# Two softmax attention stages of a four-layer kernel: one pass per batch against one stream over all batches

**Profile.** The page is one execution under the profiler, slowest core; times in us unless marked ns, Lnnn a source line. Parts: engine busy times, 40 slices in busy tenths (PEclk is TensorE's granted clock), DMA queues, the critical chain, the costliest instruction groups (busy, mean ns, idle before and its releaser), DMA issues. The chain is left out here.

```text
span 3077.3 us, 38451 instructions
## 1 busy us (share of the span) xinstructions
PE 2205.5 (72%) x14604; PEld 1479.0 (48%) x14604; DVE 1753.1 (57%) x3576; ACT 759.5 (25%) x1587; POOL 97.6 (3%) x308
## 2 busy tenths in 40 slices
PE   5667664883888889544462996975789787778847
PEld 5656542562444444343352655861334333465536
DVE  2332346346666665453336535566998989773266
ACT  1122121110444444101110432223314141231103
POOL 2000000000010000000001310000000000000000
PEclk9865565555777876555555556985555555585558
DMA  2000010000000000000000000012000000000000
GB/s 76 34 21 15 34 43 8 0 0 0 1 1 1 1 1 1 1 0 0 0 0 0 1 1 1 1 24 55 12 1 12 1 1 0 1 1 0 0 0 9
DMA packets 15354, 27.79 MB, mean 9 GB/s; under 512 B 7739, under 2 KB 13618, under 8 KB 14436
## 3 DMA queue, kind: packets, MB, share of 16 engines
q1 hardware_dynamic: 14675, 25.46, 3.2%
q0 software_dynamic: 512, 0.03, 0.0%
HBM read 22.54 MB, written 2.95 MB: 8 GB/s over the span
## 5 line engine op out<-in xcount | busy, mean ns | idle before, releaser
L2060 DVE TENSOR_REDUCE l2a_score<-ps 128x96 f32<-128x1536 f32 (+2 forms) x252 | 391.9, 1598 | 60.2 <-PE ps L1972 35.1
L1969 PE MATMUL ps<-l2a_moving,l2a_steady 60*128 60x512 bf16 x684 | 243.4, 613 | 57.8 <-ACT l2a_moving L2159 27.1
L745 ACT ACTIVATE l0f_probs_t<-ps 96x384 f32<-96x384 f32 x336 | 159.7, 489 | 173.8 <-PE ps L673 117.5
L830 DVE TENSOR_REDUCE l0f_neg_max<-ps 96x1 f32<-96x288 f32 (+4 forms) x240 | 129.0, 552 | 107.2 <-PE ps L653 99.9
L673 PE MATMUL ps<-l0f_qT,l0f_kT 99*96 99x384 bf16 x336 | 136.8, 418 | 10.7 <-DVE l0f_qT L737 9.4
L653 PE MATMUL ps<-l0f_kT,l0f_qT 96*96 96x288 bf16 (+4 forms) x448 | 139.6, 355 | 4.0 <-DVE l0f_neg_half L830 3.8
L2013 PEld LDWEIGHTS ps<-l2a_v,l2a_weightT 128*128 128x128 f32 (+3 forms) x400 | 93.4, 321 | 39.7 <-issue 32.5
L2013 PE MATMUL ps<-l2a_v,l2a_weightT 128*128 128x64 f32 (+3 forms) x400 | 109.7, 433 | 0.0
L650 PE MATMUL ps<-mask,ident 96*96 96x96 bf16 (+2 forms) x304 | 82.7, 272 | 34.6 <-DVE l0f_neg_max L830 18.3
L1990 PE MATMUL ps<-pack_w,l2a_weight 128*128 128x128 f32 x200 | 62.3, 436 | 55.4 <-DVE l2a_weight L2077 47.6
L2124 ACT ACTIVATE l2a_powers<-l2a_best,l2a_neg_max 128x8 f32<-128x8 f32 x72 | 21.6, 300 | 311.3 <-DVE l2a_neg_max L2082 311.3
(11 more groups left out here) (614 smaller groups left out, 4917.1 us busy)
## 6 DMA issues: line engine op xcount, KB each, us to landing
fno_mixw<-in_fw_mix SPq DMA_DIRECT2D x4, 2304.0 KB, 7.8
txt_weights<-in_pack_up SPq DMA_DIRECT2D x2, 1294.0 KB, 12.0
l_parts<-l2p_split SPq DMA_DIRECT2D x8, 216.0 KB, 5.2
l_loose_q<-l_parts SPq DMA_DIRECT2D x24, 72.0 KB, 2.5
l_loose<-l_parts SPq DMA_DIRECT2D x8, 216.0 KB
l_loose<-in_c_sum_moving SPq DMA_DIRECT2D x1, 936.0 KB
l_loose<-in_c_sum_moving SPq DMA_DIRECT2D x1, 864.0 KB
pack_w<-in_pack_w SPq DMA_DIRECT2D x1, 752.0 KB
```

The lines of the kernel that those rows point to most:

```text
L745: act.activation(probs_t[:, j % (2 * G), :, :], ps[0:Q, 4 + j % 2, 0:E * Q].rearrange("p (e n) -> p e n", e=E), ACT.Exp).then_inc(probs_re ...
L830: dve.tensor_reduce(out, src, AX.X, ALU.max, negate=True).then_inc(reduced, 1)
L1969: mm = pe.matmul(dst, steady[rows_p, b % 2, 128 * t:128 * t + 128], moving[rows_p, b % 2, 512 * u:512 * u + 512], start=True, stop=(u < t))
L2060: dve.tensor_reduce(score[:, i % 3, R * u0:R * u1], src, AX.X, ALU.max).then_inc(reduced, 1)
```

**Old kernel.**

- time, median of 3 runs: 3075.33 us (3074.11 to 3076.03)
- the profiled execution: its time / its span: 3079.12 us / 3077.3 us
- mean granted TensorE clock: 0.618
- TensorE matmul busy: 2205.5 us (72%)
- TensorE weight load busy: 1479.0 us (48%)
- VectorE busy: 1753.1 us (57%)
- ScalarE busy: 759.5 us (25%)
- GpSimd busy: 97.6 us (3%)

**Task.**

```python
# layer 3, on x = layernorm(h)
Q = jnp.einsum('bsd,de->bse', x, Wq) + bq
K = jnp.einsum('bsd,de->bse', x, Wk) + bk
V = jnp.einsum('bsd,de->bse', x, Wv) + bv
scale = 1.0 / jnp.sqrt(jnp.asarray(Q.shape[-1], dtype=jnp.float32))
scores = jnp.einsum('bqd,bkd->bqk', Q, K) * scale
weights = jax.nn.softmax(scores, axis=-1)
return jnp.einsum('bqk,bkd->bqd', weights, V)

h = h + _L0_attn_ref(_layernorm(h, axis=-1), ...)      # softmax(Q K^T + bias) V, then a projection
...                                                    # layers 0 to 2
h = h + _L3_attn_ref(_layernorm(h, axis=-1), L3_attn_Wq, L3_attn_bq, ...)
h = h + _L3_ffn_ref(...)
```

**Modification.** The class `Attention` and both loops go; one function, `dense_attention`, does all four batches of a stage in one stage, as a stream of slots. Queries and keys are split into three bfloat16 parts each (ScalarE the first part, VectorE the other two, GpSimd copies of the first), stacked in pairs on 128 partitions, so that three bfloat16 matmuls over a stack of 128 rows give the products of parts. The scores are computed twice: `first_scores` with queries in partitions, for VectorE to take the row maximum, eight slots ahead; and `turned_scores` with keys in partitions, into which a matmul of three rows of ones adds the negative maximum (split in three bfloat16 parts) and, in layer 0, three matmuls with the identity add the bias, from a turned table that comes as a new input `strip_t` (96 x 1056 float32) and is split on VectorE. ScalarE takes the exponentials straight from PSUM; they are the moving operand of the product, whose weights are the values with a column of ones, so the row sums come out as row 64. The product, 65 rows x 576 queries, adds up over the six key tiles in PSUM, is copied out, turned back and divided once per batch. The projections and turns of a batch ("rounds") share one pair of PSUM banks and lie at fixed slots among the units; batch b+1 is projected while batch b is under way. The copy of a batch of the input ahead of its pass is gone, and layer 0 writes its result over its input.

The diff, cut to its core:

```diff
--- before.py
+++ after.py
-class Attention:
...
+        def dense_attention(name, src_all, qkv, score_scale, v_scale, add_to, bias=None):
...
+            F_FROM = -8
+            ROUNDS = {"turn_x": -12, "query": -11, "key": -10, "value": -9, "turn_max": -1, "turn_out": 10}
+            FIRST, LAST = -12, T * (B - 1) + 12
+            at_slot = {}
+            for b in range(B):
+                for kind, slot in ROUNDS.items():
+                    at_slot.setdefault(T * b + slot, []).append((kind, b))
+            for items in at_slot.values():
+                items.sort(key=lambda item: item[0] == "turn_max")
+            rounds = [item for slot in sorted(at_slot) for item in at_slot[slot]]
+            round_of = {item: n for n, item in enumerate(rounds)}
+            units = []
+            for slot in range(FIRST, LAST):
+                if 0 <= slot < T * B:
+                    units.append(("turned", slot))
+                if 0 <= slot - F_FROM < T * B:
+                    units.append(("first", slot - F_FROM))
+            unit_of = {u: n for n, u in enumerate(units)}
...
+                    def project(b, which):
+                        new_round((("query", "key")[which], b))
+                        pe.wait_ge(x_ready, b + 1)
+                        for c in range(2):
+                            mm = pe.matmul(banks(slice(0, 128), MISC)[:, c, :], twice[:, which, :], xTs[:, HALF * c:HALF * c + HALF],
+                                           start=True, stop=True)
+                        mm.then_inc(round_ready, 1)
...
+                    def first_scores(i):
+                        b, t = divmod(i, T)
+                        n = unit_of[("first", i)]
+                        if n >= 2:
+                            wait_unit(pe, n - 2)
+                        if t == 0:
+                            pe.wait_ge(stacks_ready, 2 * b + 2)
+                            pe.wait_ge(repeats_ready, b + 1)
+                        tile = slice(Q * t, Q * t + Q)
+                        for j, (q, k) in enumerate(((q01, k01), (q01, k10), (q02, k20))):
+                            for c in range(2):
+                                mm = pe.matmul(unit_banks(n, slice(0, Q))[:, c, :], q[:, b % 3, tile],
+                                               k[:, b % 3, HALF * c:HALF * c + HALF], start=(j == 0), stop=(j == 2))
+                        mm.then_inc(scored, 1)
+                    def turned_scores(i):
+                        b, k_tile = divmod(i, T)
+                        n = unit_of[("turned", i)]
+                        if n >= 2:
+                            wait_unit(pe, n - 2)
+                        if k_tile == 0:
+                            pe.wait_ge(max_ready, b + 1)
+                        tile = slice(Q * k_tile, Q * k_tile + Q)
+                        for j, (q, k) in enumerate(((q01, k01), (q01, k10), (q02, k20))):
+                            for c in range(2):
+                                pe.matmul(unit_banks(n, slice(0, Q))[:, c, :], k[:, b % 3, tile],
+                                          q[:, b % 3, HALF * c:HALF * c + HALF], start=(j == 0), stop=False)
+                        if bias is not None:
+                            for j in range(3):
+                                for c in range(2):
+                                    at = S - Q - Q * k_tile + HALF * c
+                                    pe.matmul(unit_banks(n, slice(0, Q))[:, c, :], ident16[:, :], bias_parts[:, j, at:at + HALF],
+                                              start=False, stop=False)
+                        for c in range(2):
+                            mm = pe.matmul(unit_banks(n, slice(0, Q))[:, c, :], ones3[:, :], maxT[:, b % 2, HALF * c:HALF * c + HALF],
+                                           start=False, stop=True)
+                        mm.then_inc(turned_scored, 1)
+                    def product(i):
+                        b, k_tile = divmod(i, T)
+                        pe.wait_ge(powers_ready, i + 1)
+                        if k_tile == 0:
+                            pe.wait_ge(value_ready, b + 1)
+                            if b >= 1:
+                                pe.wait_ge(out_copied, b)
+                        for c in range(2):
+                            mm = pe.matmul(banks(slice(0, D + 1), OUT)[:, c, :], v1[:, b % 3, k_tile, :],
+                                           powers[:, i % 2, HALF * c:HALF * c + HALF], start=(k_tile == 0), stop=(k_tile == T - 1))
+                        mm.then_inc(product_ready, 1)
+                    pe.wait_ge(weights_ready, 1)
+                    for slot in range(FIRST, LAST):
+                        if 0 <= slot < T * B:
+                            turned_scores(slot)
+                        if 0 <= slot - F_FROM < T * B:
+                            first_scores(slot - F_FROM)
+                        if 1 <= slot <= T * B:
+                            product(slot - 1)
...
+                    def exponential(i):
+                        n = unit_of[("turned", i)]
+                        act.wait_ge(turned_scored, i + 1)
+                        if i >= 2:
+                            act.wait_ge(product_ready, i - 1)
+                        act.activation(halves(powers[:, i % 2, :]), unit_banks(n, slice(0, Q)), ACT.Exp, scale=score_scale)\
+                           .then_inc(powers_ready, 1)
+                    def copy_out(b):
+                        act.wait_ge(product_ready, T * (b + 1))
+                        if b >= 2:
+                            act.wait_ge(round_ready, round_of[("turn_out", b - 2)] + 1)
+                        act.copy(halves(outT[:, b % 2, :]), banks(slice(0, D + 1), OUT)).then_inc(out_copied, 1)
...
+                def _(pool):
+                    for b in range(B):
+                        pool.wait_ge(q_first, b + 1)
+                        pool.tensor_copy(q02[0:D, b % 3, :], q01[0:D, b % 3, :])
+                        pool.wait_ge(k_first, b + 1)
+                        pool.tensor_copy(k10[D:128, b % 3, :], k01[D:128, b % 3, :])
+                        pool.tensor_copy(k20[D:128, b % 3, :], k01[D:128, b % 3, :]).then_inc(repeats_ready, 1)
...
+                    def query_parts(b):
+                        dve.wait_ge(q_first, b + 1)
+                        low, first = slice(D, 128), q01[D:128, b % 3, :]
+                        link(dve.tensor_tensor(halves(rest[low, :]), banks(low, MISC), halves(first), ALU.subtract))
+                        dve.sem_inc(round_freed, 1)
+                        link(dve.tensor_copy(first, rest[low, :]))
+                        dve.tensor_tensor(q02[low, b % 3, :], rest[low, :], first, ALU.subtract).then_inc(stacks_ready, 1)
+                        dve.wait_ge(stacks_ready, 2 * b + 1)
+                    def key_parts(b):
+                        dve.wait_ge(k_first, b + 1)
+                        link(dve.tensor_tensor(halves(rest[:, :]), banks(slice(0, 128), MISC), halves(k01[:, b % 3, :]),
+                                               ALU.subtract))
+                        dve.sem_inc(round_freed, 1)
+                        link(dve.tensor_copy(k10[0:D, b % 3, :], rest[0:D, :]))
+                        dve.tensor_tensor(k20[0:D, b % 3, :], rest[0:D, :], k10[0:D, b % 3, :], ALU.subtract)
+                        dve.wait_ge(repeats_ready, b + 1)
+                        dve.tensor_copy(k01[D:128, b % 3, :], rest[D:128, :]).then_inc(stacks_ready, 1)
+                    def reduce(i):
+                        b, t = divmod(i, T)
+                        n = unit_of[("first", i)]
+                        dve.wait_ge(scored, i + 1)
+                        src = unit_banks(n, slice(0, Q))
+                        if bias is None:
+                            dve.tensor_reduce(neg_max[:, b % 2, t:t + 1], src, AX.XY, ALU.max, negate=True).then_inc(reduced, 1)
+                        else:
+                            at = S - Q - Q * t
+                            link(dve.tensor_tensor(halves(biased[:, i % 2, :]), src, halves(bias[0][:, at:at + S]), ALU.add))
+                            dve.tensor_reduce(neg_max[:, b % 2, t:t + 1], biased[:, i % 2, :], AX.X, ALU.max, negate=True)\
+                               .then_inc(reduced, 1)
+                    def parts(b):
+                        dve.wait_ge(reduced, T * (b + 1))
+                        if b >= 2:
+                            dve.wait_ge(round_ready, round_of[("turn_max", b - 2)] + 1)
+                        split3(dve, link, [max_parts[:, b % 2, :, j] for j in range(3)], neg_max[:, b % 2, :], max_rest[:, :])
+                        dve.sem_inc(parts_ready, 1)
+                    def finish(b):
+                        dve.wait_ge(round_ready, round_of[("turn_out", b)] + 1)
+                        src = ps[0:Q, MISC, 0:80 * T].rearrange("p (t n) -> p t n", n=80)
+                        link(dve.reciprocal(inv_sum[:, :], src[:, :, D]))
```

(113 more changed lines are left out.)

148 lines of the change are left out of this document (81 added, 67 removed).

**Effect.** Change in run time: -3.5%.

| | before | changed |
|---|---|---|
| time, median of 4 runs | 3074.72 us (3062.05 to 3076.03) | 2973.23 us (2964.66 to 2978.85) |
| profiled execution: time / span | 3079.12 / 3077.3 us | 2978.85 / 2977.0 us |
| mean granted TensorE clock | 0.618 | 0.652 |
| attention of layer 0 | 181.4 us | 140.1 us |
| attention of layer 3 | 180.4 us | 112.0 us |

The ratio is 0.9651 (95% interval 0.962 to 0.9683): 3.5% faster. A stage is measured from the end of the last VectorE operation ahead of it to the start of the first VectorE operation behind it, both read off the timeline (by this measure layer 0's attention before lay at 502.4 to 683.8 us and layer 3's at 2775.4 to 2955.8). The kernel before has one run more here than in the first table. The two stages give back 361.8 - 252.0 = 109.8 us, and the profiled execution shows 9.5 us of that lost in stages that nobody touched.

What follows compares the result with a forecast made beforehand. TensorE was taken to set the pace, with the gain hanging on its clock. Attention of 118 us in layer 3 and 144 in layer 0, 262 against 360, gains 98 us: 2977 us, 8 times in 10 between 2935 and 3055.

Steps and rivals of the forecast that it cites:

- slots are no shorter at 1.2 GHz: Attention stages: at 1.2 GHz a slot takes 5.3 us in layer 3, no less than today, and 1.4 us more in layer 0.
- the gain hangs on the clock: Both attention stages: at 2.4 GHz slots take about 2.65 and 3.35 us, a gain of 98 us; at 0.50, 56 us slower.
- the clock would rise because TensorE hardly waits: Attention streams: a unit is always ready, so TensorE hardly waits and its clock goes from 0.50 to 1.00, 2.4 GHz.
- The row that I had leaned on: Profile row of today's kernel: TensorE fed without gaps holds 1.00; 175 matmuls in 20 us show that loads add little.
- The way to the other side: Both attention stages: waits between units keep the clock at 0.50, 416 us in all, 56 us slower, 3131 us; chance of slower 0.07.
- The terms: Layer 3: 64 + 24 + 15 + 15 = 118 us; layer 0: 80 + 24 + 15 + 15 and 10 = 144 us.
- The 15 us set aside for loads and stalls: In each attention stage, 15 us for loads and for stalls on VectorE's part splitting.
- 10 us for the bias: Layer 0's attention: 10 us for loading and splitting the bias.

**Why the prediction was right in its time, and what its reason missed.**

**The main cause.** The change gains because it puts the scores on 128 rows of TensorE's array. With that the granted clock of the two attention stages rises from 0.50 to 0.86 and 0.91, and to 1.00 once their streams run. The changed kernel with the score matmuls cut to 64 of their 128 rows, the same instructions otherwise, took 3143.2 us, 72.3 us more than the kernel before on the same chip: its stages needed 421.7 us at a clock of 0.50, where the changed kernel needs 252.0 us (granted 0.86 and 0.91) and the kernel before 361.8 us at 0.50. So the full rows are worth 421.7 - 252.0 = 169.7 us, and without them the restructuring costs 421.7 - 361.8 = 59.9 us. A second pair says the same with another type: with float32 scores in the same stream, 64 rows gave stages of 476.3 us at 0.50 and 128 rows 273.6 us at 0.91 and 0.92.

**The time** was forecast at 2977 us and measured at 2973.2 us, a gain of 101.5 us against 98. That it came within 4 us is in part luck: the two stages gave back 11.8 us more than forecast, and the whole program showed 8.3 us less than the stages gave. And the reason on which the clock rested was wrong, as told below.

**That slots are no shorter at 1.2 GHz and the gain hangs on the clock** was right, and it carried the forecast. A slot is the stream's work for one tile of queries and one of keys, forecast at 5.3 us in layer 3 at 1.2 GHz. With 64 rows, at 0.50, it took 5.8 us, and the stages 188.9 us in layer 3 and 232.8 us in layer 0, more than the 180.4 and 181.4 us of before.

**That the clock would rise because TensorE hardly waits** was the step that failed. TensorE did hardly wait (19.19 of 20 us busy in the stream), and the clock did rise, but the one does not follow from the other. Three traces speak against it. Within a pass the kernel before was busy 15.62 of 15.62 us at 0.50. The stream with float32 scores of 64 rows was busy 40.00 of 40 us at 0.50. And with a forced wait of 0.73 us in each slot the changed kernel was busy 24.05 of 30 us at 1.00. The row that I had leaned on, a stretch of layer 1's experts in the kernel before, busy 20.00 of 20 us at 1.00, is made of other matmuls than the attention's: 72 bfloat16 ones over 128 rows, on three lines of which one is shown, beside 103 short float32 ones over 85. I read the missing gaps and not the rows. The Trainium skill, "TensorE: Matmul & The Clock Gate", section "What's actually happening", says that a gate holds the clock down by default and that activity releases it. The two levels agree with these traces. Being busy was not enough here, by the 40.00 of 40 us at 0.50.

```profile
L1373 PE MATMUL ps<-pack_w,l1f_experts_hidden 85*96 85x64 f32 x103 | 9.7, 246 | 0.0
L81 PE MATMUL ps<-l1f_experts_ab,up_pp 128*85 128x384 bf16 x24 | 7.8, 326 | 0.0
```

**How far the rows go.** That 64 rows cost the full clock and 128 give it is shown for the changed kernel's stream, twice. It is no rule for all matmuls. In layer 0's feed-forward block of the kernel before, nearly all matmuls are over 96 and 99 rows, and the clock is 0.50 from 880 to 900 us (19.97 of 20 us busy) and 1.00 from 900 to 920 us (16.64 of 20 us busy). No run tells what parts these two, and none put the scores on 96 rows.

**The way to the other side** was given as waits that keep the clock at 0.50, with 185 and 231 us for the stages and 3131 us in all. The sizes came close, in the run with 64 rows: 188.9 and 232.8 us, 3143.2 us. The condition was wrong: it is fewer rows that bring it about. With waits added to the changed kernel (each unit of scores waits for the one just before it), it took 3030.4 us, and its stages 310.5 us.

**The terms.** Layer 3 was forecast at 118 us and took 112.0; layer 0 at 144 and took 140.1. A slot of layer 3 was 2.94 us where I had 2.65, since a bfloat16 matmul of 288 columns costs 0.14 us in the stream (six in 0.83 us, start to start) and not 0.12; that makes 24 x 0.29 = 7.0 us. The 15 us set aside for loads and stalls covered it; TensorE's waits in the stream, from 2773 to 2853 us, were 4.0 us. In layer 0 the first scores came 5.0 us later into the stage than in layer 3, where I had 10 us for the bias. The stages gave 109.8 us, 12 more than forecast, and 9.5 us of it did not reach the end in the profiled execution, because the untouched stages took 2725.0 us for 2715.5. In eight other kernels with the same untouched stages they took from 2715.5 to 2735.6 us, so much of it can be scatter between runs. But all nine kernels lie on one side: measured against the kernel before on the same chip, and with 361.8 us for its stages there too, each took 3 to 23 us more than its own stages account for (8.3 us for the change itself, by the medians). So a part may be constant. The cause is open.

**Where the clock is still low.** The first batch of each stage is a chain in which the engines take turns, from the turned input to the first scores. In the changed kernel's timeline, TensorE's steps of it in layer 3 run at the low clock (0.50 from 2742.0 to 2755.5 us, busy 7.70 of 13.5 us) and with waits between them:

```profile
2743.56 1.17 PE L2157 MATMUL ps<-pack_w,x_all 96*64 96x96 f32 x6 [16.12 <-DVE l3a_v L2401]
...
2745.73 2.29 PE L2165 MATMUL ps<-l3a_xTs,l3a_twice 65*128 65x288 f32 x4 [1.00 <-DVEq L2341]
...
2749.60 2.29 PE L2165 MATMUL ps<-l3a_xTs,l3a_twice 65*128 65x288 f32 x4 [1.58 <-DVEq L2348]
...
2753.54 2.18 PE L2172 MATMUL ps<-pack_w,l3a_xTs 65*96 65x64 f32 x12 [1.66 <-DVEq L2358]
```

The first scores start at 2755.5 us, 13.8 us into the stage. In layer 0 they start 18.9 us in (523.2 - 504.3), since VectorE first waits for the bias table and splits it.

**What to carry to other kernels.**

Before counting on the full clock, look at how many rows the matmuls of the stage fill, not only at TensorE's busy share: here a stream that was busy all the time, with scores over 64 rows and products over 96, stayed at 1.2 GHz, and the same stream with scores over 128 rows ran at 2.4. Rows are a thing to look at and no threshold, as another stage had both levels at 96 and 99 rows. Price a restructured TensorE stage at both clock levels; if it wins only at one, name the row of the same trace that shows that level with the same rows, type and gaps. When a forecast of the time comes true, cut its cause out once more before believing the reason.

**What the runs showed of the hardware that I had not expected.**

- In the changed kernel's stream rows, not gaps of this size, decided the clock: 0.50 at 39.19 of 40 us busy with 64 rows, 1.00 at 24.05 of 30 us busy with 128 rows and waits of 0.73 us.
- 128 rows are not needed everywhere: matmuls nearly all over 96 and 99 rows ran at 1.00 in one piece of layer 0's feed-forward block (16.64 of 20 us busy) and at 0.50 in the piece before it (19.97 of 20 us busy).
- The rows have no price of their own at one clock: six bfloat16 matmuls of 288 columns took 1.64 us at 0.50 with 64 rows. The Trainium skill, "TensorE: Matmul & The Clock Gate", section "Why this matters for your kernels", states that a matmul of 32 rows takes as long as one of 128. Our traces agree for 64 and 128, as the changed kernel's own matmuls of 128 rows at 0.50 show:

```profile
543.48 1.64 PE L2216 MATMUL ps<-l0a_q,l0a_k 128*96 128x288 bf16 x6 [0.81 <-ACT l0a_maxT L2288]
```

- Float32 is no obstacle to the full clock: nine float32 matmuls of 128 rows added to each unit of the kernel before lifted it to 0.77 in layer 3's stage, just as nine bfloat16 ones did.
- Three extra bfloat16 matmuls of 128 rows in each unit of the kernel before left the clock at 0.50, and the two stages took 47.4 us more; nine lifted it to 0.71 and 0.77, and the stages took 9.1 us more.
- Splitting score matmuls into thirds, each with its own weight load, cost 10.8 us in both stages together (262.8 us against 252.0). At the full clock eighteen narrow ones took 0.90 us from start to start where six wide ones took 0.83; the rest is in part a clock that rose later (0.87 against 0.91 in layer 3).
